# Corner weights of the first deformable layer: from a PSUM bank to an SBUF tile

## The diff under test

The first layer gets an SBUF tile `corner_w` for the weights; the last layer keeps PSUM bank 6. Every engine runs the same instructions in the same order as before. On DVE in the first layer the four multiplications of line 852 write to SBUF, and line 883 reads both its inputs from SBUF, where it had one from PSUM. The SBUF tiles allocated after `iu` lie 1008 bytes further on in each partition.

```diff
-        W4 = PS[:, 6, 0:4 * CT].rearrange("p (r q) -> p r q", q=4)
+        W4 = (sb("corner_w", [P, 4 * CT])[:, :] if att else PS[:, 6, 0:4 * CT]).rearrange("p (r q) -> p r q", q=4)
```

## What the kernel has to compute

```python
sampled = (hh * hw)[:, None] * gather(y0, x0) + (hh * lw)[:, None] * gather(y0, x0 + 1) \
        + (lh * hw)[:, None] * gather(y0 + 1, x0) + (lh * lw)[:, None] * gather(y0 + 1, x0 + 1)
sampled = sampled * mask[:, None]
return jnp.einsum('nckw,ock->nohw', sampled, wk)   # cut: shapes flattened
```

## Baseline

| what | us |
| --- | --- |
| median of 3 runs (14162.11 to 14221.47) | 14167.45 |
| the profiled execution | 14118.1 |
| its span, first to last instruction | 14115.9 |
| first layer, seven rounds with attention and sampling | 544 to 6650 |
| first layer, closing round (sampling and skewing) | 6650 to 7330 |
| last layer | 8800 to 14116 |

### Its profile

How to read it: one execution, slowest core, us unless ns; L and a number is a source line. 1 busy time by engine, 2 the same in 40 slices (tenths; PEclk the granted TensorE clock), 3 DMA queues, 4 the chain that set the end, 5 groups by cost and what they waited for, 6 DMA issues and landing times. The chain is left out here.

```text
span 14115.9 us, 114139 instructions
## 1 busy us (share of the span) xinstructions
PE 7635.1 (54%) x29878; PEld 2752.4 (19%) x29878; DVE 6134.4 (43%) x8183; ACT 4795.1 (34%) x7391; POOL 7386.6 (52%) x7857
## 2 busy tenths in 40 slices
PE   7666676666666666666329997233233333333322
PEld 2222222222222222222112332111111111111111
DVE  2334334343343333533445665445444454544544
ACT  6544454444444444444115664111011111111100
POOL 0354554545545365464750000667676777777776
PEclk9888787788878878887559998555556555565655
DMA  0222222222222222222663334524243343433332
GB/s 8 66 76 77 81 80 79 73 78 78 77 75 75 73 84 75 78 83 81 165 162 80 83 81 91 128 92 117 92 115 106 106 118 99 116 98 101 100 95 87
DMA packets 1169070, 1280.20 MB, mean 91 GB/s; under 512 B 795966, under 2 KB 924414, under 8 KB 1164670
## 3 DMA queue, kind: packets, MB, share of 16 engines
q0 software_dynamic: 338688, 925.30, 21.6%
q1 hardware_dynamic: 815710, 347.84, 10.4%
q10 hardware_dynamic: 14368, 3.21, 0.1%
HBM read 1080.00 MB, written 195.82 MB: 90 GB/s over the span
## 5 line engine op out<-in xcount | busy, mean ns | idle before, releaser
L420 POOL DMA_INDIRECT b_gathered<-table,b_iu x3528 | 3558.4, 1009 | 2419.5 <-DVE b_sample L895 1192.4
L420 POOL DMA_INDIRECT d_gathered<-table,d_iu x3528 | 3716.0, 1053 | 1499.1 <-issue 1066.7
L516 PE MATMUL PS<-b_key 64*128 64x448 f32 (+1 forms) x5600 | 1602.8, 652 | 1213.0 <-ACT b_weights L690 909.0
L538 PE MATMUL PS<-ident,d_sample 128*128 128x128 f32 (+1 forms) x1960 | 513.3, 427 | 2815.0 <-DVE d_sample L895 1707.1
L690 ACT ACTIVATE b_weights<-PS 128x896 f32<-128x896 f32 (+1 forms) x1400 | 1273.0, 909 | 1791.5 <-remote 1189.3
L526 PE MATMUL PS<-b_weights,b_values 128*64 128x448 f32 (+1 forms) x5600 | 1545.8, 635 | 270.0 <-issue 156.2
L883 DVE TENSOR_TENSOR d_gathered<-d_gathered,PS 128x2304 f32<-128x2304 f32 x392 | 1000.7, 2553 | 857.6 <-DMA d_gathered<-table,d_iu 788.1
L693 ACT ACTIVATE b_weights<-b_weights 128x896 f32<-128x896 f32 (+1 forms) x1400 | 1332.7, 952 | 44.7
L699 ACT ACTIVATE d_sampleT<-PS 128x512 f32<-128x512 f32 x392 | 233.7, 596 | 2713.2 <-PE PS L538 1444.5
L883 DVE TENSOR_TENSOR b_gathered<-b_gathered,PS 128x2304 f32<-128x2304 f32 x392 | 999.6, 2550 | 112.7 <-DMA b_gathered<-table,b_iu 100.8
L918 DVE TENSOR_TENSOR b_x<-b_x_att,PS 128x448 f32 x56 | 34.8, 622 | 2109.2 <-PE PS L526 1623.3
(11 more groups left out here) (224 smaller groups left out, 9944.8 us busy)
## 6 DMA issues: line engine op xcount, KB each, us to landing
b_gathered<-table,b_iu POOLq DMA_INDIRECT x3528
d_gathered<-table,d_iu POOLq DMA_INDIRECT x3528
l_x_and_h<-xs SPq DMA_DIRECT2D x224, 224.0 KB, 3.9
hs<-l_hT SPq DMA_DIRECT2D x224, 224.0 KB, 2.8
d_h<-hs SPq DMA_DIRECT2D x32, 1554.0 KB
table<-b_table_rows SPq DMA_DIRECT2D x208, 128.0 KB, 1.9
table<-d_table_rows SPq DMA_DIRECT2D x208, 128.0 KB
xs<-b_key SPq DMA_DIRECT2D x14, 1568.0 KB
```

Of the source, the lines that this page charges most:

```text
L420: pool.indirect_dma_start(GB[:, g, k, :], None, tables[b], bass.IndirectOffsetOnAxis(ap=ix, axis=0)).then_inc(gathered[g], 16)
L516: mm = pe.matmul(PS[0:keys(k), 2 * (k % S_BUFS) + a, 0:CH], KEY[r, 0, k * P:k * P + keys(k)], KEY[r, 0, j * CH:(j + 1) * CH], start=True, ...
L538: mm = pe.transpose(PS[0:n, 5 + 2 * (s // 4), (s % 4) * P:(s % 4 + 1) * P], S[:, t % 2, s * P:s * P + n], K.ident[:, :])
```

## Forecast, written ahead of the run

PE was taken to hold DVE back in the seven rounds, POOL to pace the closing round. Terms 0 + 0 + 37 + 0 = +37 us on the 14167 us median gave 14204 us (+0.26%), range 14135 to 14290 us.

## Timing with the edit

The kernel now needs 4.5% less time.

The changed kernel takes 13570.28 us (median of 4 runs, 13551.31 to 13576.23), the kernel before on the same chip 14175.9 us: ratio 0.9551, 95% interval 0.9523 to 0.958. It is 4.5% faster. Ratios and intervals are of fast runs alone (a run more than 1.5% above the fastest of its kernel is left out), so a ratio can differ a little from that of two medians. I had forecast no change, with slower as the next likeliest. The profiled execution's span fell from 14115.9 to 13549.2 us.

A forecast was written before the change was run, and what follows sets the result against it.

The forecast's parts named there:

- The gathers, seven rounds: Seven rounds with attention: gathers later by 1.26 us a tile, hidden by idle time, 0 us; 432 us if uncovered.
- The covers: Seven rounds: POOL's 24 us idle a chunk, then some 9 us slack before DVE moves and 9 more before PE.
- a sign that it is wrong: Seven rounds: DVE's waits for gathered rows at line 883 growing well over 14.6 us would refute the prediction.
- What bounds the kernel now: First layer: in seven rounds gathers run ahead and DVE waits for PE; in the closing round POOL sets the pace.
- Line 852 and line 883: First-layer DVE: writing weights to SBUF costs 0, bounds a few us; line 883 +4 ns each, taken as 0.
- The hold-up: First layer: a DVE instruction with two SBUF inputs holds up a gather, which ends 0.82 us after it.
- The closing round, +37 us: Closing round: 42 tiles at +1.26 us, 53 us, less 16 us of buffer waits; bounds nothing to 62 us.
- The last layer and the places in SBUF, 0: Last layer keeps its operands, 0; first-layer tiles lying 1008 bytes further on, 0 with a few us either way.
- POOL becomes the pace of all rounds: Rival, seven rounds: POOL's lag uncovered; in part 14294 us (chance 0.12), in full 14636 us (0.03).

The follow-up runs named there:

- e5_nogather: The kernel before without the first layer's gathers and without DVE's wait for them; 12008 us, ratio 0.841 to the kernel before, chunk 66.8 us.
- e4_both: The changed kernel with the weights in SBUF in the last layer too; 13888 us, ratio 0.979 to the kernel before.
- e2_shift: The kernel before with an unused SBUF tile of corner_w's size, moving later tiles, weights still in PSUM; 14289 us, ratio 1.000.

## Afterwards

### Why the prediction was wrong, point by point

**The step that failed: "The gathers, seven rounds ... I take 0", with 432 us as its only bound.** I asked what late gathers could cost and never what early ones cost now. The covers did go, as the rival said: DVE waits 1899.0 us for gathers instead of 14.6, which the prediction had named as a sign that it is wrong. With POOL as the pace, 63 gathers of 1191 ns and their gaps make a chunk of 99.4 us. But the chunk before was neither the 85 us of POOL (63 gathers 1.254 us apart, and 0.9 us for `drain` seven times) nor the 66.8 us that e5_nogather shows for the rest; it was 114.7 us, because ACT and DVE started late behind PE: with slower gathers the late starts of line 690 fell from 1313 to 226 us. Slower gathers are a loss against 85 us and a gain against 114.7. The lower bound should have been open.

**What bounds the kernel now** had the sign in it. The earlier trace rows shows 705.7 us at line 895 "with no releaser shown", and I took it for PE being slow. PE was busy 4125 of 6106 us and POOL 3116, so neither filled the chunk. A wait with no releaser is time without an explanation, and I gave it one without asking what held ACT's line 690, where 1189.3 us of the same kind stood.

**Line 852 and line 883**: right on the path. Line 883 went from 2550 to 2559 ns where I had taken +4 ns. A write of line 852 went from 226 to 266 ns, 9 us over the layer, more than my few us, and 1 us of it in the closing round.

**The hold-up**: right in kind and size of one (end 0.82 us after DVE's instruction). The Trainium skill (page "SBUF — State Buffer", section "Who interferes with whom") says both yes and no to it; the 3.27 us gather and e4_both bear out its sentence that two SBUF inputs contend with a GpSimd instruction that reads SBUF, not the inference that a software DMA is spared.

**The closing round, +37 us**: right in kind, too small. From its first to its last weighing it went from 653.4 to 704.9 us, +51.5. From one chunk's start to the next (mean of the last four) it went from 88.9 to 102.6 us, 1.96 us a tile for my 1.26, and the mean gather rose to 1256 ns for my 1.20 us. Six chunks at that price would be 82 us; a chunk of 114.9 us before, which other waits had made long, took 102.0, so some 31 us were covered and not my 16. I took a tile in which the gather began 0.33 us into line 883; once DVE waits for gathers it weighs at once and the next gather starts 0.1 us into line 883, and waits for nearly all of it.

**The last layer and the places in SBUF, 0**: right (5316 to 5324 us; e2_shift 1.000).

**The rival "POOL becomes the pace of all rounds"** had the mechanism and the wrong sign: its 432 us were counted on top of a chunk whose length had another cause.

### What to carry to other kernels

When a wait shows no releaser, take the instruction that it should have waited for, and compare its recorded end with the start: if hundreds of us in all lie between them, suspect the bound there, whatever the busy shares say, and test it with a run that leaves the suspect out. Before pricing a delay of an engine that runs ahead, ask what its running ahead does to the others. Where POOL issues indirect DMAs beside matmuls that ACT waits for, try some 0.1 us more between two of them: here it was worth 6.5% (0.06 us more was worth 4.0%).

### What the runs showed of the hardware that I had not expected

Of the signals of PE, ACT, DVE and POOL only PE's are late. In the seven rounds before, the trace has 1087 increments for scores; set against the nearest recorded end before it, 477 came over 1 us late, the latest by 21.3 us, while none of ACT, DVE and POOL was over 0.1 us late. The delay needs gathers (without them no increment for scores is over 0.11 us behind), and gathers that follow each other 1.25 us apart with no further break: at 1.359 us it is 124 of 984. A quarter of the bytes changes nothing. Why the gathers hold PE's signals stays open. So does why the kernel before differs by 4% between chips (13730 to 14287 us).

The Trainium skill (page "Perfetto Trace Analysis", section "Tensor Engine Instruction (MATMUL, LD_WEIGHTS)") says that the end of a matmul in the trace is worked out and that its signal follows only when PSUM has acknowledged the write. The 21 us between the recorded end at 2726.70 and ACT's start at 2747.72 fit its point that the recorded end is not the time of the signal; no run here tells where between the two the time goes. The Trainium skill (page "SBUF — State Buffer", section "Who interferes with whom") also says that PE waits on no other engine. That says nothing of PE's signals: these came late in the rows above.
